# A cross-attention layer with feed-forward: biases leave the matmuls of the front, and the orders of all engines are set anew

### What is the reference?

```python
tgt1 = _layer_norm(tgt, g1, be1)                      # tgt: 8 x 256 x 256 f32
tgt  = tgt + _self_attn(tgt1, mask, Wq, bq, Wk, bk, Wv, bv, Wo, bo)   # 16 heads of 16
tgt  = tgt + (memory @ Wg.T + bg)
tgt1 = _layer_norm(tgt, g2, be2)
ff   = jax.nn.relu(tgt1 @ W1.T + b1) @ W2.T + b2      # 256 -> 1024 -> 256
return tgt + ff
```

### Which lines change?

The biases bo and bg are summed and added to x on GpSimd, and this sum takes the place of x in the residual; bv is spread by one matmul and added by VectorE as it copies the values from PSUM, a copy that ScalarE did. The gains and biases that are needed as columns come from `rows` by four small matmuls; b1 is a transfer of its own, and bo, bg and b2 are spread by one transfer of 384 KB. x comes in two halves on two queues. All queries of the first tile group (`late_queries` among them) are computed before the first scores. Some calls are split in two, and the order of calls is changed on every engine. W1 is read with the channel order (k p).

```diff
-WARM_UP = 14
+WARM_UP = 16
...
-            sp.dma_start(x_in[:, :, :], x_t).then_inc(x_loaded, 16)
+            sp.dma_start(x_in[0:P // 2, :, :], x_t[0:P // 2]).then_inc(x_loaded, 16)
...
+            sp.dma_start(wv[:, :, :], wvT.rearrange("(p k) n -> p k n", k=NK)).then_inc(wv_loaded, 16)
...
-            sp.dma_start(w1[:, :, :], w1T.rearrange("(p k) n -> p k n", k=NK)).then_inc(w1_loaded, 16)
+            sp.dma_start(w1[:, :, :], w1T.rearrange("(k p) n -> p k n", p=P)).then_inc(w1_loaded, 16)
+            sp.dma_start(late_rows[:, :, :],
+                         rows[R_BO:R_B2 + 1, :].unsqueeze(0).to_broadcast([P, 3, D])).then_inc(late_rows_loaded, 16)
...
+            def turn_rows():
 
                 pe.wait_ge(ident_done, 1)
                 pe.wait_ge(rows_loaded, 16)
+                for n, channels in enumerate(("r (p k) -> r k p", "r (k p) -> r k p")):
+                    for k in range(NK):
+                        last = pe.matmul(cols_bank[:, N_TURNED * (2 * n + k):N_TURNED * (2 * n + k + 1)],
+                                         row[:, :].rearrange(channels, k=NK)[:, k, :], ident[0:N_ROWS, 0:N_TURNED],
+                                         start=True, stop=True)
                 last.then_inc(cols_turned, 1)
 
+            def spread_bv():
+                pe.matmul(bv_bank[:, 0:D], ident[0:N_ROWS, R_BV:R_BV + 1].to_broadcast([N_ROWS, P]), row[:, :],
+                          start=True, stop=True).then_inc(bv_spread, 1)
...
+            def other_queries():
+
+                pe.wait_ge(cols_copied, 1)
+                project(other_q_bank[:, S:S + P], wq, 0, of_tile(1))
+                project(other_q_bank[:, 0:S], wq, 1, slice(0, S)).then_inc(q_ready, 1)
...
             keep_warm(WARM_UP)
-            turn_cols()
-            spread_b2()
-            open_sums()
-            open_values()
+            turn_rows()
+            keep_warm(3)
             turn_x(0)
+            spread_bv()
             turn_x(1)
+            keep_warm(2)
 
             first_queries()
-            first_keys()
-            second_queries()
-            scores(0)
-            second_keys()
+            first_keys(0)
+            first_keys(1)
+            other_queries()
+            scores(0, 0)
+            scores(0, 1)
+            other_keys()
             values(0)
+            values(1)
             turn_scores(0)
...
             turn_scores(14)
             turn_scores(15)
             first_layer(0, 0)
+            apply_v(3, 0)
+            apply_v(3, 1)
+            second_layer(0, 0)
+            project_outputs(1, 0)
             first_layer(0, 1)
-            apply_v(3)
+            project_outputs(1, 1)
+            second_layer(0, 1)
             first_layer(0, 2)
             first_layer(0, 3)
-            project_outputs(1)
-            second_layer(0, 0)
-            second_layer(0, 1)
             second_layer(0, 2)
             second_layer(0, 3)
             turn_normalized(1)
+            second_layer(0, 4)
+            second_layer(0, 5)
+            second_layer(0, 6)
+            second_layer(0, 7)
             first_layer(1, 0)
             first_layer(1, 1)
...
+            act.dma_start(x_in[P // 2:P, :, :], x_t[P // 2:P]).then_inc(x_loaded, 16)
+            act.dma_start(row[:, :], rows[0:N_ROWS, :]).then_inc(rows_loaded, 16)
             act.dma_start(wq[:, :, :], wqT.rearrange("(p k) n -> p k n", k=NK)).then_inc(wq_loaded, 16)
...
-            normalize(0, xhat, x_in, mv1, rstd1, rstd1_done, xhat_done)
-            normalize(1, xhat, x_in, mv1, rstd1, rstd1_done, xhat_done)
+            first_normalize(0)
             copy_cols()
+            first_normalize(1)
             copy_xt(0)
             copy_xt(1)
             split_bias()
...
             maximum(3)
+            copy_values()
...
-            maximum(15)
             add_residual(0)
             second_norm(0)
-            outputs(2)
-            normalize(0, that, t2, mv2, rstd2, rstd2_done, that_done)
+            maximum(15)
+            second_normalize(0)
             copy_normalized(0)
-            outputs(3)
+            turn_outputs(2)
+            invert_sums(2)
+            divide_outputs(2)
+            turn_back(2)
...
+            def add_biases():
+
+                pool.wait_ge(late_rows_loaded, 16)
+                pool.tensor_tensor(bias_sum[:, :], late_rows[:, 0, :], late_rows[:, 1, :], ALU.add).then_inc(bias_sum_done, 1)
+                pool.wait_ge(x_loaded, 2 * 16)
+                pool.wait_ge(bias_sum_done, 1)
+                pool.tensor_tensor(x_bias[:, :, :], x_in[:, :, :], bias_sum[:, :].unsqueeze(1).to_broadcast([P, NT, D]),
+                                   ALU.add).then_inc(x_bias_done, 1)
...
             take_off(5)
+            add_biases()
             take_off(7)
```

More of the change, by code:

```diff
@@ L41 @@
 K_PARTS = (0, 1, 0, 1)
[L43 to L48, removed]
+COLUMN_VECTORS = ("b1",)
+ROW_VECTORS = ("g1", "be1", "bq", "bk", "g2", "be2", "bv", "bo", "bg", "b2")
+N_TURNED = 6
+R_BV, R_BO, R_B2 = 6, 7, 9
+N_ROWS = R_BV + 1
+C_G1, C_BE1 = 0, 1
+C_BQ, C_BK, C_G2, C_BE2 = (2 * N_TURNED + n for n in range(2, N_TURNED))
 SUB_ON_SCALAR = (2, 6, 10, 14)
-WARM_UP = 14
+WARM_UP = 16
 def build(nc, x, ctxT, mask, wqT, wkT, wvT, woT, wgT, w1T, w2T, cols, rows, eye, select, out):
@@ L103, in build @@
         var2, rstd2 = sb("var2", [P, NT]), sb("rstd2", [P, NT])
-        that = sb("that", [P, NT, NK, P])
+        that = sb("that", [P, NT, D])
         tT = sb("tT", [P, NT, NK, P])
@@ L123, in halves, with column @@
             return t[:, :].rearrange("p (h c) -> p h c", h=2)
+        def column(c, k):
+            return col[:, c + k * N_TURNED:c + k * N_TURNED + 1]
         def of_tile(t):
@@ L187, in keep_warm @@
                 for _ in range(products):
-                    pe.matmul(score_bank[0][:, 0:D], blank[:, 0:P], blank[:, :], start=True, stop=True)
-            def turn_cols():
+                    pe.matmul(av_bank[:, 0:D], blank[:, 0:P], blank[:, :], start=True, stop=True)
+            def turn_rows():
                 pe.wait_ge(ident_done, 1)
[L193 to L199, removed]
-                pe.wait_ge(rows_loaded, 16)
[L201 to L204, removed]
-                last.then_inc(cols_turned, 1)
@@ L207, in spread_b2 @@
[L207 to L222, removed]
+                pe.wait_ge(rows_loaded, 16)
@@ L240, in first_queries, with first_keys, other_keys @@
                 project(q_bank[:, 0:P], wq, 0, of_tile(0)).then_inc(q_ready, 1)
[L242 to L251, removed]
-                pe.wait_ge(q_done, DUO)
[L253 to L262, removed]
+            def first_keys(t):
+                if t == 0:
+                    pe.wait_ge(wk_loaded, 16)
+                    pe.wait_ge(bv_copied, 1)
+                else:
+                    pe.wait_ge(xt0_done, 2)
+                    pe.wait_ge(xt1_done, 2)
+                last = project(k_bank[:, of_tile(t)], wk, 0, of_tile(t))
+                if t == 1:
+                    last.then_inc(k_ready, 1)
+            def other_queries():
+                pe.wait_ge(cols_copied, 1)
+                project(other_q_bank[:, S:S + P], wq, 0, of_tile(1))
+                project(other_q_bank[:, 0:S], wq, 1, slice(0, S)).then_inc(q_ready, 1)
+            def other_keys():
+                pe.wait_ge(q_done, DUO)
+                project(other_k_bank[:, 0:S], wk, 1, slice(0, S)).then_inc(k_ready, 1)
             def values(t):
@@ L268, in values, with scores @@
                     last = pe.matmul(halves(v_bank)[:, t, :], xT[:, k, of_tile(t)], wv[:, k, :],
-                                     start=False, stop=k == NK - 1, skip_group_check=True)
+                                     start=k == 0, stop=k == NK - 1)
                 last.then_inc(v_ready, 1)
-            def scores(o):
+            def scores(o, j):
                 t, m = divmod(o, NK)
[L275 to L287, removed]
+                if j == 0:
+                    pe.wait_ge(q_done, DUO if o == 0 else 3 * DUO)
+                    if m == 0:
+                        pe.wait_ge(k0_done, 1)
+                    else:
+                        pe.wait_ge(k1_done, 1)
+                for r in range(STRIPS):
+                    if o > 0 and j == 0:
+                        pe.wait_ge(max_done, ((o - 1) * STRIPS + r + 1) * DUO)
+                    last = pe.matmul(halves(score_bank[r])[:, j, :], q_own[strip(r), m, j, of_tile(t)], k_all[strip(r), m, :],
+                                     start=True, stop=True)
+                    if j == DUO - 1:
+                        last.then_inc(scores_ready, 1)
             def turn_scores(i):
@@ L305, in turn_scores, with apply_v @@
                 last.then_inc(turned, 1)
-            def apply_v(o):
+            def apply_v(o, j):
                 t, m = divmod(o, NK)
-                if o == 0:
+                if o == 0 and j == 0:
                     pe.wait_ge(v_copied, 1)
```

(156 more changed lines are left out.)

106 lines of the change are left out of this document (54 added, 52 removed).

### What does the profiler show before the change?

One profiled execution on the slowest core, in us unless ns is written; L12 is line 12 of the kernel. 1 busy time (PEld: TensorE's weight loads), 2 busy tenths in 40 slices (PEclk: granted clock), 3 DMA queues, 4 the chain that ended last, 5 costly groups with the idle time before them and its releaser, 6 DMA issues.

```text
span 61.2 us, 1195 instructions; the slowest of 8 cores (58.4 to 61.2 us)
## 1 busy us (share of the span) xinstructions
PE 52.3 (85%) x442; PEld 41.1 (67%) x442; DVE 27.7 (45%) x120; ACT 23.2 (38%) x51; POOL 17.2 (28%) x27
## 2 busy tenths in 40 slices
PE   3989999799989996999499949369999996999920
PEld 2639626596757793877387846349798884998800
DVE  3129300505394394344985999620072554242020
ACT  0270200542539379360675293475534002332000
POOL 4305100000089289200991674900000340000000
DMA  0595999998920000000000000000000000200002
GB/s 0 171 219 132 332 323 263 336 274 300 320 80 16 0 0 0 0 0 0 0 11 0 0 0 0 0 0 16 0 0 0 0 0 0 86 0 0 0 0 86
DMA packets 2911, 4.54 MB, mean 74 GB/s; under 512 B 341, under 2 KB 1882, under 8 KB 2778
## 3 DMA queue, kind: packets, MB, share of 16 engines
q1 hardware_dynamic: 2464, 3.93, 22.6%
q10 hardware_dynamic: 442, 0.54, 2.8%
HBM read 4.21 MB, written 0.26 MB: 73 GB/s over the span
## 4 chain that ended last, share of the span: by engine, by line
PE 67%; DVE 11%; ACT 7%; DMA 6%; issue 3%; POOL 2%; DVEq 0%
PE score_bank L375 11%; PE turn_bank L304 8%; PE score_bank L284 7%; DMA col<-in_cols 6%; PE turn_bank L384 6%; PE score_bank L384 6%; PE av_bank L318 5%; PE turn_bank L232 5%; DVE masked L618 5%; ACT probsT L497 3%; PE av_bank L220 3%; PE sum_bank L214 3%; PE turn_bank L208 2%; POOL masked L738 2%; PE turn_bank L202 2%
## 5 line engine op out<-in xcount | busy, mean ns | idle before, releaser
L738 POOL TENSOR_TENSOR masked<-masked,top 128x512 f32<-128x512 f32 x12 | 12.3, 1040 | 18.6 <-DVE top L618 18.5
L618 DVE CUSTOM_DVE_ANT_0 masked<-score_bank,mask_bias 128x256 f32<-128x256 f32 x32 | 11.3, 420 | 5.5 <-PE score_bank L284 5.5
L497 ACT ACTIVATE probsT<-turn_bank 128x512 f32<-128x512 f32 x16 | 8.9, 595 | 8.6 <-PE turn_bank L304 8.6
L304 PE MATMUL turn_bank<-ident,masked 128*128 128x128 f32 x64 | 8.8, 278 | 0.2 <-POOL masked L738 0.2
L304 PEld LDWEIGHTS turn_bank<-ident,masked 128*128 128x128 f32 x64 | 7.0, 141 | 2.0 <-issue 1.3
L375 PE MATMUL score_bank<-tT,w 128*128 128x128 f32 x56 | 7.2, 280 | 1.2 <-ACT tT L501 1.2
L375 PEld LDWEIGHTS score_bank<-tT,w 128*128 128x128 f32 x56 | 6.6, 192 | 1.8 <-ACT tT L501 1.6
L318 PE MATMUL av_bank<-probsT,v_cols 128*32 128x128 f32 x128 | 4.3, 275 | 2.2 <-ACT probsT L497 2.2
L733 POOL TENSOR_TENSOR rstd<-var,minus_half 128x1 f32<-128x1 f32 x4 | 2.2, 553 | 13.2 <-DVE var L565 13.1
L509 ACT ACTIVATE hid<-score_bank,col 128x128 f32<-128x128 f32 x11 | 3.6, 367 | 5.1 <-PE score_bank L375 5.1
L318 PEld LDWEIGHTS av_bank<-probsT,v_cols 128*32 128x32 f32 x128 | 3.3, 109 | 3.1 <-issue 3.0
(11 more groups left out here) (77 smaller groups left out, 63.0 us busy)
## 6 DMA issues: line engine op xcount, KB each, us to landing
w<-in_W1T SPq DMA_DIRECT2D x1, 1024.0 KB, 11.7
w<-in_W2T SPq DMA_DIRECT2D x1, 1024.0 KB, 13.5
x_in<-in_x SPq DMA_DIRECT2D x1, 256.0 KB, 3.4
wk<-in_WkT SPq DMA_DIRECT2D x1, 256.0 KB, 3.7
mask_in<-in_mask SPq DMA_DIRECT2D x1, 256.0 KB, 5.8
wq<-in_WqT ACTq DMA_DIRECT2D x1, 256.0 KB, 7.0
ctx<-in_ctxT SPq DMA_DIRECT2D x1, 256.0 KB, 7.4
wv<-in_WvT ACTq DMA_DIRECT2D x1, 256.0 KB, 8.2
```

The lines of the kernel that those rows point to most:

```text
L304: last = pe.transpose(dst[:, j, k, :], masked[:, i % RING, j, k * P:(k + 1) * P], ident[:, :])
L497: act.activation(probsT[:, i % RING, :, :, :], src, ACT.Exp, scale=sign / ROOT).then_inc(exp_done, 1)
L618: dve.tensor_tensor_reduce(masked[:, ring, j, :], halves(score_bank[i % STRIPS])[:, j, :], mask_bias[:, t, :], 1.0, LOWEST, ALU.add, ALU.m ...
L738: pool.tensor_tensor(masked[:, ring, :, :], masked[:, ring, :, :], top[:, ring, :].unsqueeze(2).to_broadcast([P, DUO, S]), ALU.subtract).t ...
```

### How long did it take before?

| | before |
|---|---|
| time, median of 3 runs | 63.12 us |
| time of the profiled execution | 63.04 us |
| span of the profiled core (slowest of 8, 58.4 to 61.2) | 61.2 us |
| TensorE busy / weight loads | 52.3 us (85%) / 41.1 us |
| VectorE, ScalarE, GpSimd busy | 27.7, 23.2, 17.2 us |
| granted TensorE clock, cores 0 to 7 | 0.971, 1.000, 0.998, 1.000, 1.000, 1.000, 0.967, 0.995 |
| transfers | 4.54 MB in 2911 packets |

### Did it help?

Faster: a run takes 9.3% less time than it did.

The kernel after takes 57.55 us (median of 4 runs, 57.14 to 58.84), before it took 63.12 us. The ratio is 0.907, 95% interval 0.899 to 0.916.

A forecast was written before the change was run, and what follows sets the result against it. The prediction took TensorE to bound the kernel where the change acts, with the chain of waits through its front. 63.1 us less 1.8 at the scores and 1.3 later gave 60.0 us, range 58.4 to 61.8.

The forecast's parts named there:

- the front: Up to the first scores: 3.71 us of removed matmuls less 0.5, 0.8 and 0.6 us, a net gain of about 1.8 us.
- what comes later: After the first scores: pieces moved off the chain or covered by other products, counted as 1.3 us gained.
- TensorE's work there stays: After the first scores: TensorE keeps its work and VectorE takes the values' copy, so only 1.3 us are counted.
- three pieces of the chain of waits: Late queries' turn through ScalarE (0.81 us), outputs ahead of the second normalization (0.51 us), copy before the last first layer (0.47 us).
- busy almost without a break until the second layer: Slowest core: TensorE was said to be busy this way from 1.06 us on, with the chain through its front.
- worst case: Low clock through first scores, GpSimd's bias sums delaying its subtractions, waits on VectorE: 63.9 us; slower was given 0.05.
- removed matmuls: In the front: the matmuls opening the biases in PSUM, 1.71 us and 2.00 us, are dropped, 3.71 us.
- The added half of the queries: Ahead of the scores: doing all of the first query half early adds about 0.5 us.
- the clock: Queries and keys starting at 9.2 us run at 1.2 GHz, costing some 1 us more; 0.6 in the sum.
- the early queries run at the lower level: In the front: queries and keys that start at 9.2 us run at 1.2 GHz.
- The rise that the forecast put at about 11 us: Most cores were said to run the front at the lower clock speed until about 11 us.

### Why was the prediction wrong?

**The main cause of the outcome is the new order of calls, on TensorE and VectorE together.** With these orders alone in the kernel before, front and biases untouched, it took 58.50 us against 63.21 us: 4.7 us of the 5.6 us that the whole change brings. Of this, 3.75 us lie between the first turn of scores and the first layer, where TensorE idled for 3.88 us and now idles for 0.41, and 0.90 us lie in the two layers. With all orders put back under the new front, the same two stages lost 3.65 and 0.91 us, and the time was 1.8% under that of before (0.9 to 2.7%). Front, banks and biases are thus worth about 1 us more (0.9 us by the difference of the two gains, 1.3 us by that of the ratios 0.928 and 0.907); which part of them brings it wasn't tried. Small moves of calls on ScalarE and GpSimd went along with the orders and weren't tried apart.

**The direction was right, the size was not:** 60.0 us was forecast with a range of 58.4 to 61.8, and 57.55 us was measured. The shares were the wrong way round: 1.8 us were forecast for the front and 1.3 us for what comes later, and about 1 us and 4.7 us were measured. That the total came within 2.5 us owes something to these two misses standing against each other.

**The step that failed: "TensorE's work there stays", with 1.3 us for all that comes after the first scores.** The sum counted three pieces of the chain of waits that the change moves away. TensorE's timelines show 5.22 us in the attention (from the first turn of scores to the first layer, the stretch) and 0.90 us in the layers, less 0.54 us that the stage before the first turn grew by, 5.6 us in all. Two things were missed:
- TensorE was said to be busy almost without a break until the second layer. In the stretch it was busy for 19.07 of 22.95 us. The 3.88 us of idle time were there to be read in the trace of before, as five waits: 2.23 us of products with v for the exponents, 1.04 us for the normalized tile, 0.60 us for its copy. They were the ceiling of what an order can take from the idle time, and the new order took nearly all of them. The sum had none of the waits for the exponents, the largest part. They are gone because other work of TensorE now stands between the fourth turn of an octet (four steps that share one product with v) and that product, so the exponents run behind it: three turns and a group of scores in the first octet, the products of memory with Wg in the second, two turns in the third.
- Work also left the stretch, so "TensorE's work there stays" was wrong as such. The values of the second tile and the late queries are computed ahead of it; TensorE's busy time there fell from 19.07 to 17.49 us. Under the same orders the new front made the stretch 1.47 us shorter (19.20 to 17.73), under the old orders 1.57 us. Of this the stage ahead of it takes 0.54 us back.

**In the attention neither half of the order would have done.** Under the new front the stretch takes 21.38 us with both old orders, 21.34 us with TensorE's new one alone (GpSimd's last five calls old as well), 22.70 us with VectorE's new one alone, and 17.73 us with both. The halves weren't tried in the kernel before. The 0.9 us of the layers don't need the pair: they take 16.59 us with TensorE's new list and VectorE's old one, and 17.43 us with both old. With only TensorE's changed, VectorE stood for 3.28 us at outputs that now come later, although scores for its maxima were ready, and TensorE then lost 1.76 us waiting for those maxima and 1.80 us waiting for the normalized tile. With only VectorE's changed, TensorE waited 2.1 us for outputs that now stand late in VectorE's list. The Trainium skill says in "PSUM — Partial Sum Buffer", section "Engine vs sequencer instructions", that the queues of VectorE and ScalarE are strict first-in, first-out and that matmuls keep their program order. The trace agrees: all scores for the next maxima were finished for the last 2.1 of VectorE's 3.28 us, behind the call that waited. That the gain of an order is a property of two lists was in no term of the prediction; its worst case mentioned waits on VectorE, and in this change they did not come.

**The front: 1.8 us forecast at the first scores, 0.39 us measured on the slowest cores.** That removed matmuls count almost in full was right: with work of the same shapes put back into the new front, the time rose by 3.1 us. Three sizes were wrong. First, the queries started at 10.06 us, not at 9.2: against 3.71 us removed stood, on the chain, a start 0.54 us later (the rows' landing), 0.30 us more for the turned rows and 1.18 us of blank products. Second, from there to the first scores the core needed 4.56 us where it had needed 3.01 us. The added half of the queries was put at 0.5 us and the clock at 0.6 to 1 us; together they cost 1.55 us, the upper end of it. Third, the stage from the first scores to the first turn grew by 0.54 us, as both values' products now stand there; the prediction had no term for it. At the first turn of scores nothing of the front's gain was left (18.24 us before, 18.39 us after), since products of the stretch now stand ahead of it. What the front gave shows in the shorter stretch behind it.

**The clock.** The forecast that the early queries run at the lower level held: on the core with the longest span, eight passes of keys took 1.92 us where 1.06 us were needed before, and on the eight cores they took 1.79 to 1.92 us. The rise that the forecast put at about 11 us for most cores came later on the slowest core even before: four passes of queries at 12.00 us took 1.04 us, where four like them at 21.70 us took 0.61 us. The Trainium skill has the default state of TensorE's clock throttled and released by activity ("TensorE: Matmul & The Clock Gate", Part 1, "What's actually happening"). This case's trace agrees on the slowest core, whose products get faster only during the query products, past 12 us. On another core, with the same program, the higher level was there at 5.7 us, behind which its grant fell again, to a mean of 0.61 from 8 to 10 us and 0.53 from 10 to 12 us; TensorE had been busy for 0.95 us of the window from 4 to 6 us and without a pause from 5.7 us on. An early start by itself isn't the reason for the slow products either: with work of the removed shapes put back, keys that started at 14.19 us still took 1.91 us on one core, while in the kernel before keys at 12.88 us took 1.06 us. What sets the moment of the rise stays open. Leaving out the five blank products made queries 0.6 us and scores 0.5 us earlier, so these didn't pay visibly either, but the time (57.06 us) can't be told apart from the change's.

**The worst case** was 63.9 us, from a low clock, waits on VectorE and GpSimd's bias sums. That these sums would delay GpSimd's subtractions did not happen: they add 1.5 us to its busy time, and TensorE's waits after name only ScalarE in the stretch, for 0.2 us.

### What carries over to other kernels?

Where fixed lists of calls are tied by semaphores, take the idle time of the bounding engine in the stretch, wait by wait, as the ceiling of what a new order can save there, not the few pieces of the chain that the diff names; here 3.88 us were there and 3.5 us were won. Change the lists of the two engines that feed each other as a pair, and try each half only to learn: here, in the attention, TensorE's half alone won 0.04 us and VectorE's half alone lost 1.3 us, both together won 3.65 us. Where work is removed from the front, count in the same sum what is put in its place (here 1.18 us of blank products and the added queries) and the clock at which the rest runs.

### What did the runs show of the hardware?

- In the front the granted clock is printed as 1.00 for the slowest core of the kernel after, while its eight small products took 1.84 us and those of another core 1.05 us. The level there had to be read from durations. The Trainium skill warns in "TensorE: Matmul & The Clock Gate", Part 1, "Seeing it yourself", that the clock events of a trace have been seen to be unreliable and are to be cross-checked; this trace agrees, with 1.00 printed beside 1.84 us and beside 1.05 us for the same passes.
- Within one program and one execution the cores' clocks rise at different times (on one core before 5.7 us, with a fall behind it, on another past 12 us). The first scores started between 12.8 and 14.6 us over the eight cores, and every later stage then had the same length within 0.02 us: the spread of the spans (53.5 to 55.4 us) is made in the front.
- With TensorE's old order under the new front, TensorE of one core was busy for 0.73 and then 1.12 us of two windows of 2 us, and its grant fell to 0.50, as on three more of the eight cores. Another core was busy for 0.88 and 0.98 us of the same windows and kept 1.00. The fall cost 1.6 us, about a quarter of what that kernel lost. A fall in the attention cost one core 1.57 us (22.91 us against 21.34) with VectorE's old order, and one in the layers cost another 1.58 us (19.01 us against 17.43) with all orders old.
